# Feed-forward operands as two float32r halves without scaling, with the low halves made by GpSimd in the last three quarters

### What is the reference?

```python
x = x + xattn(layernorm(x), ctx, ctx, Wq, bq, Wk, bk, Wv, bv, Wo, bo)   # 8 x 256 rows of 128, 16 heads
x = x + ffn(layernorm(x), Wg, Wu, Wd)

def ffn(h, Wg, Wu, Wd):              # 8 experts, 128 -> 512 -> 128
    acc = zeros_like(h)
    for wg, wu, wd in zip(Wg, Wu, Wd):
        acc = acc + (silu(h @ wg) * (h @ wu)) @ wd
    return acc
```

### What was edited?

The halves are float32r instead of float16, and nothing is scaled any more: the weight maxima (eight reductions in the attention slots), the exchange of the maximum between partitions, the factors and VectorE's scaling of all 24 weight pieces go. A weight's low half overwrites its float32 value in place, and so does h's. In quarters two to four GpSimd makes the low half of h, and VectorE makes the normalized rows for the next quarter, which GpSimd made before. In the first quarter VectorE still makes the low half of h. TensorE's loops over the experts are written out. ScalarE waits for the weight loads, where VectorE did.

```diff
-        w32 = sb("w32", [P, 3, E, WE])
-        w16 = sb("w16", [P, 6, E, WE], F16)
+        whi = sb("whi", [P, 3, E, WE], F32R)
+        with nc.sbuf_tensor("w32", [P, 3, E, WE], F32) as w32:
+            pass
+        wlo = sb("wlo", [P, 3, E, WE], F32R)
...
# gpsimd
-            for c in range(2, NC):
-                root2(c)
-                rows2(c)
+            def low(i, u):
+                pool.wait_ge(s_hh, i + 1)
+                pool.tensor_tensor(hl[u], h32[u], hh[u].bitcast(F32), ALU.subtract).then_inc(s_hlp, 1)
+
+            def lows(e):
+                for u in range(FT):
+                    low(e * FT + u, u)
+
+            for c in range(1, NC):
+                with pool.Fori(E * c, E * c + E_MID) as e:
+                    lows(e)
+                if c + 1 < NC:
+                    root2(c + 1)
+                with pool.Fori(E * c + E_MID, E * c + E) as e:
+                    lows(e)
...
# scalar
             def weight_high(m, e):
-                act.wait_ge(s_wsc, e * 3 + (m + 1))
-                nc.scalar.copy(w16[:, m, bass.ds(e, 1), :], w32[:, m, bass.ds(e, 1), :]).then_inc(s_wh, 1)
+                nc.scalar.copy(whi[:, m, bass.ds(e, 1), :], w32[:, m, bass.ds(e, 1), :]).then_inc(s_wh, 1)
...
             exps(U - 1, 1, True)
+            for n in range(E // 2):
+                act.wait_ge(s_w[n], 48)
             weights(0)
...
-                nc.scalar.activation(sg[u], ps[:, u % 2, :], ACT.Silu, scale=fac[:, 0:1]).then_inc(s_sg, 1)
+                nc.scalar.activation(sg[u], ps[:, u % 2, :], ACT.Silu).then_inc(s_sg, 1)
...
# vector
-            for n in range(E // 2):
-                dve.wait_ge(s_w[n], 48)
             for u in range(4):
                 slot(u, u // 2, u, u)
-                if u > 0:
-                    weights_max(u - 1)
...
-                    if v % 2 == 0:
-                        weights_max(n * 2 + (v // 2 + 1))
...
-            weights_max(E - 1)
             slot(U - 3, B - 2, 1, U - 3)
-            dve.wait_ge(s_wme, E)
-            nc.vector.tensor_reduce(wmax[:, :], wmaxe[:, :, :], AX.X, ALU.max).then_inc(s_wmax, 1)
...
             norm2_rows(0)
-            dve.wait_ge(s_wb_ps, 1)
...
-            weight_scale(0, 0)
-            weight_scale(1, 0)
-            weight_scale(2, 0)
             slot(U - 2, B - 1, 2, U - 2)
...
-            def hidden(i, u):
+            def hidden(i, u, settled):
                 dve.wait_ge(s_u, i + 1)
                 dve.wait_ge(s_sg, i + 1)
-                nc.vector.scalar_tensor_tensor(out=h32[u], in0=ps[:, 2 + u % 2, :], scalar=fac[:, 1:2],
-                                               in1=sg[u], op0=ALU.mult, op1=ALU.mult).then_inc(s_h, 1)
+                if settled:
+                    dve.wait_ge(s_d, i - 3)
+                nc.vector.tensor_tensor(h32[u], ps[:, 2 + u % 2, :], sg[u], ALU.mult).then_inc(s_h, 1)
...
-                    if split and u < 3:
-                        weight_scale(u, e + 1)
...
             for c in range(1, NC):
-                body(E * c, False, c)
+                body(E * c, False, c, False)
                 with dve.Fori(E * c + 1, E * c + E_MID) as e:
-                    body(e)
+                    body(e, lows=False)
                 if c + 1 < NC:
                     norm2(c + 1)
...
+                if c + 1 < NC:
+                    norm2_rows(c + 1)
...
# tensor
             def three(dst, m, e, cols, hi, lo, start, stop):
-                ws_hi = w16[:, m, bass.ds(e, 1), cols].rearrange("p a c -> p (a c)")
-                ws_lo = w16[:, 3 + m, bass.ds(e, 1), cols].rearrange("p a c -> p (a c)")
+                ws_hi, ws_lo = whi[:, m, e, cols], wlo[:, m, e, cols]
                 nc.tensor.matmul(dst, ws_hi, hi, start=start, stop=False)
                 nc.tensor.matmul(dst, ws_hi, lo, start=False, stop=False)
                 return nc.tensor.matmul(dst, ws_lo, hi, start=False, stop=stop)
...
             def down(i, e, u, start, stop):
-                pe.wait_ge(s_hl, i + 1)
+                if i < E * FT:
+                    pe.wait_ge(s_hl, i + 1)
+                else:
+                    pe.wait_ge(s_hlp, i + 1 - E * FT)
                 three(ps[:, 4, :], 2, e, slice(P * u, P * u + P), hh[u], hl[u], start, stop).then_inc(s_d, 1)
...
-                with pe.Fori(1, E_MID + 2) as e:
+                for e in range(1, E_MID + 2):
                     body(c, e, arriving=(c == 0))
```

More of the change, by code:

```diff
@@ L30 @@
 EPS = 1e-5
-X_SCALE = 256.0
-W_TOP = 2.0 ** 13
 def build(nc, x, ctx_in, Wq, bq, Wk, bk, Wv, bv, Wo, bo, Wg, Wu, Wd, out):
@@ L80, in build @@
         k_mask = sb("k_mask", [P, J])
-        ones3 = sb("ones3", [3, P])
         half_c = sb("half_c", [P, 4])
@@ L93, in build @@
         x1 = x_sb
-        xh = sb("xh", [P, NC, CH], F16)
-        xl = sb("xl", [P, NC, CH], F16)
+        xh = sb("xh", [P, 2, CH], F32R)
+        xl = sb("xl", [P, 2, CH], F32R)
         ctxT = sb("ctxT", [DC + 1, B, 2, LK])
@@ L99, in build @@
         q_lo = sb("q_lo", [P, B - CB, LQ], F32R)
-        q_all = w16[:, :, :, :].rearrange("p m e f -> p (m e f)").bitcast(F32R)[:, 0:R * (B - CB) * LQ].rearrange(
+        q_all = whi[:, :, :, :].rearrange("p m e f -> p (m e f)")[:, 0:R * (B - CB) * LQ].rearrange(
             "p (r b q) -> p r b q", r=R, b=B - CB)
@@ L109, in build @@
         nmax_parts = [sb(f"nmax_parts{i}", [P, 2, T, 32]) for i in range(2)]
-        prob = [sb(f"prob{i}", [P, 4, LQ]) for i in range(2)]
-        p_hi = [sb(f"p_hi{i}", [P, 4, LQ], F16) for i in range(2)]
-        p_lo = [sb(f"p_lo{i}", [P, 4, LQ], F16) for i in range(2)]
+        with ExitStack() as early:
+            prob = [early.enter_context(nc.sbuf_tensor(f"prob{i}", [P, 4, LQ], F32)) for i in range(2)]
+            p_hi, p_lo = [], []
+            for i in range(2):
+                p_hi.append(early.enter_context(nc.sbuf_tensor(f"p_hi{i}", [P, 4, LQ], F16)))
+                p_lo.append(early.enter_context(nc.sbuf_tensor(f"p_lo{i}", [P, 4, LQ], F16)))
+        with nc.sbuf_tensor("h32", [P, FT, CH], F32) as h_full:
+            h32 = [h_full[:, i, :] for i in range(FT)]
+        hl = [sb(f"hl{i}", [P, CH], F32R)[:, :] for i in range(FT)]
+        hh = [sb(f"hh{i}", [P, CH], F32R)[:, :] for i in range(FT)]
         rsum = sb("rsum", [P, T, PAIRS, 2])
@@ L115, in build @@
         oT = sb("oT", [P, LQ])
[L117 to L122, removed]
         sg = [xnT[0][:, :], xnT[1][:, :]] + [sb(f"sg{i}", [P, CH])[:, :] for i in (2, 3)]
-        h32 = [prob[i // 2][:, 2 * (i % 2):2 * (i % 2) + 2, :].rearrange("p r q -> p (r q)") for i in range(4)]
-        hh = [p_hi[i // 2][:, 2 * (i % 2):2 * (i % 2) + 2, :].rearrange("p r q -> p (r q)") for i in range(4)]
-        hl = [p_lo[i // 2][:, 2 * (i % 2):2 * (i % 2) + 2, :].rearrange("p r q -> p (r q)") for i in range(4)]
         yT = v_res[:, :, :, :].rearrange("p b r d -> p (b r d)")
@@ L141, in build @@
         s_bo, s_rep = sem("bo_loaded"), sem("weight_columns_repeated")
-        s_wsc = sem("weights_scaled")
-        s_wme = sem("expert_weight_max")
         s_qall = [sem(f"query_rows_loaded{c}") for c in range(1, NC)]
@@ L163, in build @@
         s_oT_ps, s_oT, s_wo_ps, s_x1 = sem("oT_in_psum"), sem("oT_copied"), sem("wo_in_psum"), sem("x1_ready")
-        s_wmax, s_wmT_ps, s_wm1, s_wd = sem("weight_max"), sem("weight_maxT_in_psum"), sem("weight_max_all"), sem("weight_max_diag")
-        s_wb_ps, s_fac = sem("weight_max_in_psum"), sem("factors")
         s_wh, s_wl = sem("weights_hi"), sem("weights_lo")
@@ L170, in build @@
                                                 sem("h_hi"), sem("h_lo"), sem("down_added"))
+        s_hlp = sem("h_lo_by_pool")
         s_yT, s_y_ps, s_y, s_out = sem("yT_ready"), sem("y_in_psum"), sem("y_ready"), [sem(f"rows_stored{i}") for i in range(2)]
@@ L328, in weights_low @@
                     pool.wait_ge(s_wh, e * 3 + (m + 1))
-                    pool.tensor_tensor(w16[:, 3 + m, bass.ds(e, 1), :], w32[:, m, bass.ds(e, 1), :], w16[:, m, bass.ds(e, 1), :],
+                    pool.tensor_tensor(wlo[:, m, bass.ds(e, 1), :], w32[:, m, bass.ds(e, 1), :], whi[:, m, bass.ds(e, 1), :].bitcast(F32),
                                        ALU.subtract).then_inc(s_wl, 1)
@@ L454, in rows_high @@
                 act.wait_ge(s_x2_ps, c + 1)
-                nc.scalar.activation(xh[:, c, :], ps[:, X2_BANK[c], :], ACT.Copy, scale=X_SCALE).then_inc(s_xh, 1)
+                nc.scalar.copy(xh[:, c % 2, :], ps[:, X2_BANK[c], :]).then_inc(s_xh, 1)
             for u in range(4):
@@ L493, in y_out @@
                     act.wait_ge(s_y_ps, c)
-                nc.scalar.activation(yT, ps[:, 4, :], ACT.Copy, scale=fac[:, 2:3]).then_inc(s_yT, 1)
+                nc.scalar.copy(yT, ps[:, 4, :]).then_inc(s_yT, 1)
             def body(e, fresh, split=False, after=None):
@@ L538, in _ @@
             nc.vector.memset(ctxT[DC:DC + 1, :, :, :], 1.0).then_inc(s_vset, 1)
-            nc.vector.memset(ones3[:, :], 1.0).then_inc(s_vset, 1)
```

(73 more changed lines are left out.)

### Where does the old version spend its time?

The page is one execution under the profiler, slowest core; times in us unless marked ns, Lnnn a source line. Parts: engine busy times, 40 slices in busy tenths (PEclk is TensorE's granted clock), DMA queues, the critical chain, the costliest instruction groups (busy, mean ns, idle before and its releaser), DMA issues.

```text
span 380.0 us, 7654 instructions
## 1 busy us (share of the span) xinstructions
PE 346.1 (91%) x2280; PEld 183.7 (48%) x2280; DVE 300.4 (79%) x509; ACT 230.4 (61%) x375; POOL 104.3 (27%) x88
## 2 busy tenths in 40 slices
PE   7975969995889888999999999999999999999994
PEld 6354759785754333333444344444434444444441
DVE  7998899899898999897667867776676667666664
ACT  3465656585386776775656566566656656666662
POOL 5266475876242443871000220000040000000000
PEclk9698587898579999999999999999999999999999
DMA  5993442110000000000000000000000000000000
GB/s 152 338 331 72 108 106 46 43 42 3 3 2 0 0 0 0 0 2 0 1 30 0 0 0 0 0 13 17 0 0 0 2 0 29 0 0 0 0 0 28
DMA packets 13640, 12.97 MB, mean 34 GB/s; under 512 B 1842, under 2 KB 10804, under 8 KB 13620
## 3 DMA queue, kind: packets, MB, share of 16 engines
q1 hardware_dynamic: 13620, 12.72, 12.1%
HBM read 7.73 MB, written 1.05 MB: 23 GB/s over the span
## 4 chain that ended last, share of the span: by engine, by line
PE 64%; DVE 25%; issue 5%; ACT 4%; POOL 1%; DVEq 0%; POOLq 0%; ACTq 0%
PE ps L1009 18%; PE ps L1011 17%; PE ps L1010 17%; DVE p_lo L775 4%; DVE prob L770 3%; DVE nmax L610 3%; DVE nmax_parts L615 2%; PE ps L908 2%; DVE nmax_parts L617 2%; DVE w L635 2%; DVE wmaxe L666 2%; PE ps L855 1%; PE ps L864 1%; PE ps L893 1%; PE ps L884 1%
## 5 line engine op out<-in xcount | busy, mean ns | idle before, releaser
L1009 PE MATMUL ps<-xh,w 128*128 128x512 f16 x256 | 97.6, 381 | 0.5 <-DVE xl L661 0.3
L1011 PE MATMUL ps<-xh,w 128*128 128x512 f16 x256 | 97.5, 381 | 0.0
L1010 PE MATMUL ps<-xl,w 128*128 128x512 f16 x256 | 97.5, 381 | 0.0
L775 DVE TENSOR_TENSOR p_lo<-prob,p_hi 128x512 f16<-128x512 f32 x128 | 88.2, 689 | 0.1
L487 ACT CAST p_hi<-prob 128x512 f16<-128x512 f32 x128 | 77.8, 608 | 0.4 <-DVE prob L770 0.4
L770 DVE SCALAR_TENSOR_TENSOR prob<-ps,fac,sg 128x512 f32<-128x512 f32 x64 | 48.0, 749 | 32.7 <-ACT sg L483 32.6
L770 DVE SCALAR_TENSOR_TENSOR prob<-ps,fac,xnT 128x512 f32<-128x512 f32 x64 | 47.9, 749 | 30.3 <-ACT xnT L483 30.0
L483 ACT ACTIVATE xnT<-ps,fac 128x512 f32<-128x512 f32 x64 | 44.0, 687 | 46.0 <-PE ps L1011 45.8
L483 ACT ACTIVATE sg<-ps,fac 128x512 f32<-128x512 f32 x64 | 43.9, 686 | 39.3 <-PE ps L1011 39.2
L1009 PE MATMUL ps<-p_hi,w 128*128 128x512 f16 x128 | 48.7, 380 | 7.4 <-DVE p_lo L775 7.2
L1011 PE MATMUL ps<-p_hi,w 128*128 128x512 f16 x128 | 48.5, 379 | 0.0
(11 more groups left out here) (118 smaller groups left out, 435.4 us busy)
## 6 DMA issues: line engine op xcount, KB each, us to landing
w<-in_L_ffn_Wg SPq DMA_DIRECT2D x4, 512.0 KB, 8.6
w<-in_L_ffn_Wu SPq DMA_DIRECT2D x4, 512.0 KB, 7.7
w<-in_L_ffn_Wd SPq DMA_DIRECT2D x4, 512.0 KB, 9.6
q_op<-w SPq DMA_DIRECT2D x12, 128.0 KB, 2.4
x_sb<-in_x SPq DMA_DIRECT2D x4, 256.0 KB, 3.4
w<-q_hi SPq DMA_DIRECT2D x12, 64.0 KB, 2.1
w<-q_lo SPq DMA_DIRECT2D x12, 64.0 KB, 2.0
q_op<-w SPq DMA_DIRECT2D x12, 64.0 KB, 2.1
```

The source lines that it names most:

```text
L775: nc.vector.tensor_tensor(hl[u], h32[u], hh[u], ALU.subtract).then_inc(s_hl, 1)
L1009: nc.tensor.matmul(dst, ws_hi, hi, start=start, stop=False)
L1010: nc.tensor.matmul(dst, ws_hi, lo, start=False, stop=False)
L1011: return nc.tensor.matmul(dst, ws_lo, hi, start=False, stop=stop)
```

### How long did it take before?

| | before |
|---|---|
| median of 3 runs (lowest to highest) | 382.54 us (381.26 to 382.72) |
| span of the profiled execution | 380.0 us |
| mean granted TensorE clock | 0.936 of full |
| busy: TensorE, VectorE, ScalarE, GpSimd | 346.1, 300.4, 230.4, 104.3 us |
| chain that ended last: TensorE, VectorE | 64%, 25% |
| largest shares of the chain by line | three feed-forward matmuls L1009, L1010, L1011: 18%, 17%, 17% |
| weight maxima L666 on the chain | 2% |
| TensorE idle ahead of the down product's first matmul | 7.4 us, 7.2 of them ended by VectorE's low half L775 |

### What did the forecast say?

VectorE was taken to bound the attention's second half and first feed-forward quarter, TensorE's pace the last three; 382.5 - 16 + 10 gave near 376.5 us, predicted as 376 us, range 363 to 391.

### What happened to the run time?

The edit cost 0.78% of the run time.

The kernel takes 386.10 us (median of 12 runs, 381.49 to 387.13) against 382.40 us before (20 runs). Runs over 1.5% above the fastest of their kernel count as slow and stay out of the times and ratios compared here: eight of 20 after the change (387.30 to 389.98 us; with them its median is 386.89) and one of four in the second experiment. The ratio of the two kernels is 1.0078, 95% interval 1.0053 to 1.0102: slower by 0.8% (by the two medians 1.0%), where I had forecast 1.7% faster.

What follows compares the result with a forecast made beforehand.

Steps and rivals of the forecast that it cites:

- the price of the float32r matmul: Feed-forward matmuls: some 15% over a column a clock at 256 columns, costing nothing if a weight load 512 columns hide.
- The way to the other side: Feed-forward: every 512-column float32r matmul some 15% longer, 0.24 us, a tile over 2.2 us, about 392 us; slower had chance 0.30.
- GpSimd's loop: Feed-forward, gate to down through GpSimd's low half: 3.2 us plus five matmuls, 2.15 us a tile, about 10 us over 96 tiles.
- The 2.04: Feed-forward's last three quarters: us a tile taken as the pace before the change, against 2.15 with GpSimd.
- What goes: Attention to first feed-forward quarter: weight maxima, exchange, factors and scalings leave, together about 16 us.
- the way to the first gate matmul: Ahead of the feed-forward: exchange of the maximum, factors and three scalings leave, together about 3.5 us.
- 5 from the first quarter: First feed-forward quarter, 75 us for 62 us of matmuls: 21 more scalings leave VectorE, 5 us back.

Runs made afterwards that it cites:

- the second experiment: Against the kernel after the change: float16 instead of float32r halves, GpSimd still making the low halves of h; 365.01 us, ratio 0.9527 to the kernel before.

### Why was the prediction wrong?

**Main cause.** The kernel became slower because its 1152 feed-forward matmuls of 512 columns follow each other after 0.234 us (median) with float32r operands, where it was 0.216 us with float16: 18 ns x 1152 = 20.7 us. That is more than dropping the scaling gains. With float16 halves and the rest of the change as it is, the kernel took 365.0 us; with float16 halves and VectorE's subtraction, 363.3 us; with float32r it took 386.1 and 384.6 us. The operand type is worth 21 us in both pairs, the engine of the subtraction 1.5 and 1.7 us.

**The step that failed: the price of the float32r matmul.** The prediction saw four float32r matmuls of 256 columns take 0.49 us in the attention, 15% over one column a clock, and set that excess to nothing, on the condition that it was a weight load that 512 columns would hide. It is none: when the middle matmul of each three moved 256 columns instead of 512, the step to the next fell from 234 to 117 ns, the same 0.457 ns a column, so half the excess went with half the columns. The price stood in the trace before the change. The row just ahead of the one used is of four float32r matmuls of 256 columns with full 128x128 weights, at granted clock 1.00:

```profile
63.46 0.47 PE ps L893 x4
```

That is 118 ns a matmul. By the column it gives 0.235 us for 512 columns, an estimate that the kernel after then met (0.234). The row used is of matmuls with 96 rows; why it is 5 ns a matmul longer is open. The way to the other side that the prediction named, 0.24 us for a matmul and 392 us in all, had the right mechanism and nearly the right pace; it was 6 us too long, and the 6 ns from 0.234 to 0.24 alone are worth 7 us over 1152 matmuls.

The granted clock was 1.00 (2.4 GHz) in both kernels from 110 to 370 us, so it has no part in the pace. The Trainium skill, TensorE: Matmul & The Clock Gate, section Back-to-back issue gap, gives N/2.4 + 2.5 ns as the isolated gap between two matmuls at the full clock, about 216 ns for 512 columns, and about 131 ns for a sustained stream of weight loads and matmuls. The stream of the float16 kernel agrees with the first (216 ns) and not with the second; the float32r one agrees with neither (234 ns), and the section has no figure for that type. Here the measurements decide.

**GpSimd's loop was mis-sized.** The prediction added 10 us for the low half of h on GpSimd: 3.2 us from the last gate matmul to the down product, 2.15 us a tile against 2.04 before. Moving that work alone back to VectorE took 2.0 us from the last three quarters (208.8 to 206.9 us), and the ratios to the kernel before are alike (1.0078 and 1.0080). The hand-over from ScalarE to GpSimd was taken as 0.27 us from another instruction and is 0.07 to 0.08 here; silu without its scale operand takes 0.60 us instead of 0.69; the subtraction takes 1.29 us. With the middle matmul of each three cut to 256 columns the loop through GpSimd did bind, at 2.00 us a tile. Nine float32r matmuls take 2.11 us, so TensorE sets the pace. The 2.04 was misread too: before the change the second quarter took 64.2 us for 32 tiles, 2.01 a tile with its transposes.

**What goes was about right, in sum.** The prediction said 16 us: 11 from the weight maxima and the way to the first gate matmul, 5 from the first quarter. The first gate matmul started 8.75 us earlier; in the five profiled kernels without scaling its start lies between 95.87 and 98.55 us, so this term is known to some 3 us. The first quarter went from 74.5 to 71.7 us although its matmuls cost 5.1 us more, so 7.9 us left it, about 1.1 of them a granted clock that was low at its start before the change and not after. Together 16.7 us. In the kernels with float16 halves this gain stands free: 382 to 363 us.

**Luck in the number.** The forecast of 376 us missed by only 10 us because two errors point opposite ways: a price of 20.7 us left out, and some 8 us too much charged for GpSimd; smaller terms make up the rest.

**The profile's own pointer misleads here.** After the change GpSimd's subtraction and "issue" hold 57% of the chain of work that ended last, and TensorE 24%. With the subtraction on VectorE, TensorE holds 78% of the chain, at nearly the same time. The weight load ahead of the down product waits for GpSimd (18.4 us in all), just before TensorE arrives: in one tile GpSimd ends at 192.85 us and the down matmul starts at 193.01, at TensorE's own pace. The chain seems to follow that wait, though it costs nearly nothing. The idle time of TensorE ahead of its down products, 3.0 us in all, and the step from start to start told the truth.

### What carries over to other kernels?

Before the type of a matmul's operand is changed on an engine that is already at its pace, take its price per column from start-to-start times in a trace, at two column counts if there are any: here the excess per column was paid in full in each of 1152 matmuls, while weight loads twice as long did not show in the pace. When two paths end almost together, the chain of waits may name the one that costs little; the idle time of the engine that does the work, and a run with that path removed, decide. A change made of two parts is worth taking apart: here dropping the scaling, with TensorE's loops written out, gains 18.5 us (381.8 to 363.3) and the operand type loses 21.

### What was not expected of the hardware?

Float32r and float16 matmuls of 512 columns differ by 8% at the same granted clock: 0.457 against 0.422 ns a column, the former at 256 and at 512 columns alike. The records of the weight loads differ much more, 188 ns a load with float32r and 98 with float16, and the kernel with 256 columns in the middle matmul shows that they do not set the pace:

```profile
L971 PEld LDWEIGHTS ps<-xh,whi 128*128 128x128 f32 x256 | 48.0, 188 | 11.5 <-DVE xl L666 0.5
```
```profile
L1009 PEld LDWEIGHTS ps<-xh,w 128*128 (+1 forms) x256 | 25.1, 98 | 34.7 <-issue 7.6
```

Why a float32r column takes longer was not found, nor which of the two operands causes it, since both changed together in every run. The Trainium skill, TensorE: Matmul & The Clock Gate, section Weight-path perf modes — Fast Weight Load (FWL) and DoubleRow, says that the fast weight load is not used when the input type is FP32; the 188 ns against 98 are in line with that, but no run here shows which load was used.
